# Attention over a context: the weighted sums alone in the odd beats, the rest of TensorE's work in the even ones

### What does this kernel compute?

```python
q = hidden_state @ Wq + bq
k = encoder_hidden_state @ Wk + bk
v = encoder_hidden_state @ Wv + bv
scores = jnp.einsum('bkgld,bksd->bkgls', q, k) * scale + mask     # mask is all 0 here
attn = jax.nn.softmax(scores, axis=-1)
out = jnp.einsum('bkgls,bksd->bkgld', attn, v) -> (b, l, 512)
x = out @ Wo + bo + hidden_state
y = (x - mean(x)) * rsqrt(var(x) + 1e-6) * gamma + beta
```

### What was edited?

Only the offsets move. The weighted sums go from the even to the odd beats (`PV_AT` 10 to 11). TensorE's other tasks, before in even and odd beats alike, stand in the even beats alone, two or three halves or chunks in a row. The lists of the other engines follow: VectorE's `turn` now stands in the beat of `scale`, `add0` in the beat of `back0`, and `add1` and `stats` in even beats.

```diff
-PV_AT = 10
+PV_AT = 11
-PE_WORK = [("mturn3", 16), ("k.0", -15), ("k.1", -15), ("v.0", -14), ("v.1", -13), ("q0.0", -13), ("mturn0", 4),
-           ("q0.1", -11), ("q1.0", -11), ("q1.1", -10), ("q2.0", -9), ("q2.1", -9), ("mturn1", 8), ("vturn", -7),
-           ("q3.0", -7), ("q3.1", -7), ("y0.0", 26), ("y0.1", 27), ("y0.2", 27), ("mturn2", 12), ("y1.0", 29), ("y1.1", 29),
-           ("y1.2", 30), ("y0.3", 31), ("y1.3", 31)]
+PE_WORK = [("mturn3", 16), ("k.0", -16), ("k.1", -16), ("v.0", -14), ("v.1", -14), ("q0.0", -14), ("mturn0", 4), ("q0.1", -12),
+           ("q1.0", -12), ("q1.1", -10), ("q2.0", -10), ("q2.1", -10), ("mturn1", 8), ("q3.0", -8), ("q3.1", -8),
+           ("vturn", -6), ("y0.0", 26), ("y0.1", 26), ("y0.2", 26), ("mturn2", 12), ("y1.0", 28), ("y1.1", 28),
+           ("y1.2", 30), ("y0.3", 30), ("y1.3", 30)]
-ACT_WORK = [("attn0", 16), ("mhigh3", 16), ("x0", -16), ("x1", -15), ("attn1", 20), ("mhigh0", 4), ("k", -12), ("v", -11), ("q0", -9), ("attn2", 24),
-            ("mhigh1", 8), ("q1", -8), ("norm0", 41), ("vturn", -6), ("q2", -6), ("q3", -5), ("attn3", 28), ("mhigh2", 12),
-            ("norm1", 45), ("c0", -18),
-            ("c1", -17)]
+ACT_WORK = [("attn0", 16), ("mhigh3", 16), ("x1", -16), ("k", -15), ("v", -13), ("attn1", 20), ("mhigh0", 4),
+            ("q0", -11), ("attn2", 24), ("mhigh1", 8), ("q1", -9), ("q2", -8), ("norm0", 41), ("q3", -7), ("vturn", -5),
+            ("attn3", 28), ("mhigh2", 12), ("norm1", 45), ("c0", -19), ("c1", -18), ("x0", -17)]
-DVE_WORK = [("top3", 16), ("add0", 32), ("turn1", 17), ("add1", 33), ("scale1", 18), ("back1", 19), ("stats0", 35), ("top0", 4),
-            ("turn2", 21), ("scale2", 22), ("back2", 23), ("stats1", 39), ("top1", 8), ("turn3", 25),
-            ("scale3", 26), ("back3", 27), ("top2", 12), ("turn0", 13), ("scale0", 14), ("back0", 15)]
+DVE_WORK = [("top3", 16), ("add1", 32), ("turn1", 18), ("scale1", 18), ("back1", 19), ("top0", 4), ("stats0", 36),
+            ("turn2", 22), ("scale2", 22), ("back2", 23), ("top1", 8), ("stats1", 40), ("turn3", 26),
+            ("scale3", 26), ("back3", 27), ("top2", 12), ("turn0", 14), ("scale0", 14), ("back0", 15), ("add0", 31)]
```

More of the change, by code:

```diff
@@ L51 @@
-DVE_WORK = [("top3", 16), ("add0", 32), ("turn1", 17), ("add1", 33), ("scale1", 18), ("back1", 19), ("stats0", 35), ("top0", 4),
-            ("turn2", 21), ("scale2", 22), ("back2", 23), ("stats1", 39), ("top1", 8), ("turn3", 25),
-            ("scale3", 26), ("back3", 27), ("top2", 12), ("turn0", 13), ("scale0", 14), ("back0", 15)]
-POOL_WORK = [("c1", -16), ("attn0", 16), ("mlow3", 16), ("x0", -15), ("x1", -14), ("bias", 19), ("attn1", 20), ("mlow0", 4),
-             ("k", -12), ("factors", 40), ("attn2", 24), ("mlow1", 8), ("q0", -8), ("q1", -7), ("gamma0", 42), ("q2", -5),
-             ("attn3", 28), ("mlow2", 12), ("q3", -4), ("gamma1", 45), ("c0", -17)]
@@ L59 @@
-SP_WORK = [("max3", 17), ("resid", 18), ("c", -30), ("x", -28), ("max0", 5), ("k_out", -10), ("mask", -7), ("max1", 9),
+PV_AT = 11
[3 more added lines that the diff above has]
+           ("y1.2", 30), ("y0.3", 30), ("y1.3", 30)]
@@ L60 @@
+POOL_WORK = [("attn0", 16), ("mlow3", 16), ("x0", -16), ("x1", -15), ("k", -14), ("bias", 19), ("attn1", 20), ("mlow0", 4),
+             ("q0", -10), ("attn2", 24), ("mlow1", 8), ("q1", -8), ("factors", 41), ("q2", -7), ("gamma0", 42), ("q3", -5),
+             ("attn3", 28), ("mlow2", 12), ("gamma1", 45), ("c0", -18), ("c1", -17)]
+SP_WORK = [("max3", 17), ("resid", 18), ("c", -30), ("x", -28), ("max0", 5), ("k_out", -11), ("mask", -7), ("max1", 9),
            ("stack_k", -7), ("q_out0", -6), ("stack0", -5), ("max2", 13), ("q_out1", -3), ("stack1", -2), ("out", 47)]
```

### What did one profiled run look like?

How to read it: one execution, slowest core, us unless ns; L and a number is a source line. 1 busy time by engine, 2 the same in 40 slices (tenths; PEclk the granted TensorE clock), 3 DMA queues, 4 the chain that set the end, 5 groups by cost and what they waited for, 6 DMA issues and landing times.

```text
span 657.6 us, 12076 instructions
## 1 busy us (share of the span) xinstructions
PE 600.0 (91%) x3746; PEld 323.9 (49%) x3746; DVE 514.4 (78%) x691; ACT 422.8 (64%) x679; POOL 345.2 (52%) x425
## 2 busy tenths in 40 slices
PE   2448899999999999999999999999999999997973
PEld 2435364645555555555555554646455554542412
DVE  2726777888888888888888888888888878888744
ACT  4214667676767677676867677676767676765551
POOL 5314433475565656474664666464755556543343
PEclk9759899999999999999999999999999999997977
DMA  8983726356382726456462817365563827072011
GB/s 310 297 190 117 174 87 176 124 135 188 100 227 75 190 89 170 156 138 193 106 208 81 230 63 177 128 160 171 129 193 94 229 77 183 31 175 76 35 33 64
DMA packets 58177, 95.05 MB, mean 145 GB/s; under 512 B 13728, under 2 KB 36256, under 8 KB 58144
## 3 DMA queue, kind: packets, MB, share of 16 engines
q1 hardware_dynamic: 58144, 94.66, 50.5%
HBM read 64.23 MB, written 29.36 MB: 142 GB/s over the span
## 4 chain that ended last, share of the span: by engine, by line
PE 87%; DMA 4%; DVE 4%; SPq 2%; ACT 2%; issue 1%; POOL 0%; POOLq 0%; DVEq 0%
PE s_pair L495 26%; PE work_bank L473 23%; PE sum_bank L528 19%; PE work_bank L480 16%; PE turn_bank L540 3%; DMA q_stack<-q_scratch 2%; DVE tops L746 2%; DMA biases<-in_b_qkv 1%; ACT probs L645 1%; PE turn_bank L575 1%; DMA q_scratch<-q_parts 0%; DVE wq_l L826 0%; SPq L254 0%; SPq L255 0%; DVE resid L792 0%
## 5 line engine op out<-in xcount | busy, mean ns | idle before, releaser
L746 DVE TRANSPOSE_TENSOR_REDUCE tops<-s_pair 128x32 f32<-128x1024 f32 x256 | 318.7, 1245 | 100.6 <-PE s_pair L495 91.6
L645 ACT ACTIVATE probs<-s_pair 128x1024 f32<-128x1024 f32 x256 | 262.0, 1024 | 174.5 <-PE s_pair L495 171.8
L495 PE MATMUL s_pair<-q_stack,k_stack 50*128 50x512 f32 (+1 forms) x1024 | 194.3, 453 | 26.0 <-DVE tops L746 12.3
L495 PEld LDWEIGHTS s_pair<-q_stack,k_stack 50*128 50x128 f32 (+1 forms) x1024 | 78.5, 187 | 134.7 <-DVE tops L746 85.2
L528 PE MATMUL sum_bank<-probs,v_ones 128*32 128x512 f32 x1024 | 140.0, 619 | 1.1 <-ACT probs L645 1.1
L401 POOL TENSOR_TENSOR attn_l<-attn,attn_h 128x256 fp32r<-128x256 f32 x64 | 47.1, 736 | 76.7 <-ACT attn_h L675 76.7
L473 PE MATMUL work_bank<-xT_h,wq_h 128*128 128x256 f32 x256 | 78.4, 306 | 4.7 <-DVE wq_l L826 4.7
L444 POOL TENSOR_TENSOR resid<-resid,bo_row 128x1024 f32<-128x1024 f32 x16 | 38.0, 2375 | 65.7 <-DMA resid<-in_x 65.7
L473 PE MATMUL work_bank<-xT_l,wq_h 128*128 128x256 f32 x256 | 72.0, 281 | 0.0
L473 PE MATMUL work_bank<-xT_h,wq_l 128*128 128x256 f32 x256 | 71.9, 281 | 0.0
L473 PEld LDWEIGHTS work_bank<-xT_h,wq_h 128*128 128x128 f32 x256 | 49.0, 191 | 27.7 <-issue 27.4
(11 more groups left out here) (75 smaller groups left out, 774.1 us busy)
## 6 DMA issues: line engine op xcount, KB each, us to landing
q_scratch<-q_parts SPq DMA_DIRECT2D x32, 512.0 KB, 3.9
q_stack<-q_scratch SPq DMA_DIRECT2D x64, 256.0 KB, 4.9
c_full<-in_ctx_cols SPq DMA_DIRECT2D x16, 512.0 KB, 5.3
x_full<-in_x_cols SPq DMA_DIRECT2D x16, 512.0 KB, 5.9
q_stack<-q_scratch SPq DMA_DIRECT2D x64, 128.0 KB, 5.7
resid<-in_x SPq DMA_DIRECT2D x16, 512.0 KB, 4.7
out_y<-normed SPq DMA_DIRECT2D x15, 512.0 KB, 5.8
k_scratch<-k_parts SPq DMA_DIRECT2D x16, 256.0 KB, 2.1
```

The lines of the kernel that those rows point to most:

```text
L495: last = nc.tensor.matmul(dst[:, h, :], k_stack[par][r, grp, st * P:(st + 1) * P], q_stack[par][r, GROUPS * grp + 2 * pair:GROUPS * grp + ...
L645: nc.scalar.activation(probs[:, 2 * (i % 4):2 * (i % 4) + 2, :], s2_pair[:, :, :], ACT.Exp).then_inc(exp_done, 1)
L746: nc.vector.tensor_reduce(tops[:, grp, st, :].rearrange("p (k n) -> p k n", k=2)[:, :, 16 * pair:16 * (pair + 1)], s1_pair[:, :, :].rearra ...
```

### How long did it take before?

| | us |
|---|---|
| median of 3 runs | 667.38 (662.38 to 668.49) |
| the profiled execution, its own time | 659.39 |
| its span | 657.6 |

### Did it help?

Change in run time: +4.8%.

The changed kernel takes 696.57 us (median of 4 runs, 692.71 to 701.67), the kernel before 664.88 (median of 4). The ratio is 1.048, with a 95% interval of 1.039 to 1.057: 32 us slower. The profiled execution took 701.67 us, its span is 699.9. Lines of code stand one lower than before (L745 is the maximum, L494 the scores).

A forecast was written before the change was run, and what follows sets the result against it. TensorE was taken to set the pace, busy without a gap in the full part. Per batch -1.0 + 1.4 = +0.4 us, with lateness up to +1.5, over some 14 batches +6 to +21 us: 677.5 us, range 664 to 690.

The forecast's parts named there:

- the sum: Per full batch: -1.0 + 1.4 = +0.4 us, with lateness up to +1.5; over some 14 full batches +6 to +21 us.
- the maximum's loop: VectorE starts 0.54 us after the scores and takes 1.25, so scores follow one another by 1.84 us at best.
- The direction and its mechanism: Slower: odd beats hold only 1.67 us, so TensorE waits 0.17 in each of 8, 1.4 us back per batch.
- The saving: TensorE's projection halves: each separate piece costs about 0.24 us more; 8 pieces instead of 12 save 1.0 us per batch.
- VectorE's lateness: Up to three beat pairs with transposition and scaling 0.2 us late, plus a moved addition: 0 to 1.1 us per batch.
- an addition moved beside a back-transposition: On VectorE, such an addition was to cost some 0.3 us more, within the 0 to 1.1 us per batch.
- The start and the drain: Both ends of the span: with less TensorE work, they should barely move.

### Why was the prediction wrong in size, though not in direction?

The prediction was 677.5 us, range 664 to 690, on the sum -1.0 us a batch (TensorE's pieces joined) +1.4 (odd beats shorter than the maximum's loop) +0 to 1.1 (VectorE late), over 14 batches. The kernel took 696.57, against 664.88 before. In the full part a batch went from 36.56 to 38.55 us, +2.0, where +0.4 to +1.5 had been forecast. The main cause of the outcome: joining TensorE's pieces saves some 1.4 us a batch, but the short beats it makes wait for the maximum, 1.5 us, which undoes it, and on top come 0.9 us from one ScalarE task that now stands ahead of its data, 0.6 from a late VectorE and 0.3 from two smaller waits.

- **The direction and its mechanism held.** The two pairs of score banks exist once, so the next scores for the maximum can't start before VectorE has read the last. An odd beat with scores and weighted sums alone needs 1.66 us of TensorE and lasts 1.85, since the maximum needs 0.54 + 1.25 and the release. With the maximum cut to half its columns (and two ScalarE tasks moved) seven of the eight odd beats fell to 1.66. At 0.19 us a beat that is 1.5 us for eight, for which 1.4 had been summed. The eighth didn't fall, since another ScalarE task of the change, `q0`, is also one beat ahead of its data and holds it at 1.93.
- **The saving held.** Joining the pieces of projection work was to save 1.0 us a batch. With half of the maximum left out in both kernels, and a wait of 0.68 us on GpSimd's rounding moved away by reordering its list, a batch took 35.41 us against 36.51: 1.1 us saved, with 0.27 us of that hold by `q0` still in it, so the joining itself gave an estimated 1.4. The waits give back more than that.
- **VectorE's lateness came to some 0.6 us a batch of the 0 to 1.1, but mostly not where it was forecast.** Once the two ScalarE tasks were moved a batch took 37.59 us, and without any wait it would have taken an estimated 35.14 (35.41 less the 0.27). Of these 2.4 us of waits 1.5 are the floor, 0.2 GpSimd's rounding in beat 0 and 0.1 the hold by `q0` beyond the floor, which leaves 0.6. The prediction had VectorE late by up to 0.2 in each of three beats with a transposition and a scaling, by a product of 0.86 us (its own terms, 0.54 + 1.25 + 0.67 + 0.21 + 0.86, add to 3.53 and not to 3.6). But 0.86 is the mean of unlike cases. The product takes 0.42 us in beat 2 and 0.9 in beat 6, and the maximum behind it is late by less than 0.1; in beat 10 it takes 1.26 to 1.44 beside a GpSimd instruction, and the maximum behind it, and then the scores, come late, some 0.4 us a batch. Beat 15, where an addition moved beside a back-transposition, is 0.2 over the floor, where 0.3 had been put. Taking ScalarE's normalisation out of beat 9 gave nothing back (685.73 us against 684.46), since VectorE ended that wait as well. The Trainium skill, page "SBUF — State Buffer", section "Who interferes with whom", says that a VectorE instruction with two inputs in SBUF contends with a GpSimd instruction that reads it, and that the port pair the two share is an exclusive lock. The trace agrees in the main: the product takes three times as long there and ends 0.28 us after GpSimd's instruction.
- **The step that failed is the sum, which lists what can hold TensorE's scores and has only VectorE in it.** The other reader of the score banks was not followed: ScalarE's list changed too, and no task in it was compared with the beat in which TensorE now finishes its data. Task `k` (copying k's projection) moved to beat 1, but the semaphore it waits for is raised by the last matmul of v's projection, in beat 2. In ScalarE's order it stands ahead of the exponential of beat 2, so that exponential starts 2.4 us after its scores are ready, and TensorE's second scores of beat 3 wait 0.79 us. **This hold is what the prediction missed: with that one task a beat later, and all else as changed, the kernel took 684.46 us, 12 us less**; a batch fell from 38.55 to 37.64, which is +1.1 over before and inside the +0.4 to +1.5 forecast. In the kernel before, the same task moved ahead of its data, with nothing else touched, cost 15 us (677.89 against 663.26, a batch 1.1 us longer).
- **The start and the drain, which were to barely move, moved as well.** In the profile with `k` a beat later, whose span is 21.5 us over that of the kernel before (679.1 against 657.6), batches 1 to 14 account for 13.7 of it, the first batch for 4.3 (37.9 us instead of 33.6) and the last for 3.9 (37.7 instead of 33.8). The last batch ran at a lower granted clock, 0.70 instead of 0.90 (third number from the right; first the kernel before, then the one with `k` later):

```profile
588.00:622.00 34.00, 27.71 (x154) 10.10 (x152) 28.53 (x40) 18.90 (x25) 12.66 (x17) 0.90 0.23 57
...
605.00:645.00 40.00, 35.76 (x160) 13.11 (x158) 31.06 (x43) 20.28 (x27) 12.61 (x17) 0.70 0.21 58
```

So the 32 us of the outcome are 12 of the hold by `k` and 20 of the rest, the larger part. Of those 20 some 15 are the +1.1 us in 14 batches, and the rest, less surely, the two ends. How much of the ends is the change and how much the clock stays open: in the changed kernel's own profile, 5 us above its median, the first batch took 46.2 us at a granted clock of 0.50 (below).

The Trainium skill, page "Perfetto Trace Analysis", section "Tensor Engine Instruction (MATMUL, LD_WEIGHTS)", states that ScalarE, VectorE and GpSimd execute strictly first in, first out. The trace agrees: between 362.5 and 365.0 ScalarE does nothing, though from 363.3 on the scores for its next exponential lie ready.

### What carries over to other kernels?

When work is regrouped on the engine that sets the pace, check every task of the other engines against the new place of the instruction that raises its semaphore (here the end of v, not the end of k), and look at what stands behind that task in the same engine: a task one beat ahead of its data cost 12 us of 697. A second one cost almost nothing while the short beats waited for the maximum anyway (1.92 us against 1.85), and 0.27 us a batch once they didn't: a hold can lie hidden under another wait. And before pooling work into long and short beats, compare the short beat with the longest loop through a buffer that exists once: below it (1.66 against 1.85 us) the saved time turns into waits, and the long beats don't shrink to pay for it.

### What of the hardware was not expected

- The fill ran at either level of TensorE's clock in profiles of nearly the same program. From 50 to 60 us the granted clock (third number from the right) was 0.50 in the kernel after and 0.97 in that with `k` a beat later, and the first batch took 46.2 and 37.9 us. With `norm0` later as well it was 0.50 and 46.2 us again. In the kernel after TensorE did nothing from 35 to 40 us, in the one with `k` later it was busy for 1.01 us there. The first lines below are of the kernel after, from 35 to 40 and from 50 to 60 us:

```profile
35.00:40.00 5.00, 0.00 (x0) 0.00 (x0) 0.00 (x0) 0.00 (x0) 0.00 (x0) 0.50 0.90 195
...
50.00:60.00 10.00, 7.30 (x28) 4.93 (x28) 4.37 (x5) 0.97 (x4) 5.15 (x3) 0.50 0.34 124
```

and this one of the kernel with `k` later:

```profile
50.00:60.00 10.00, 6.31 (x42) 4.55 (x40) 6.26 (x6) 1.80 (x5) 5.53 (x4) 0.97 0.17 62
```

  At 1.2 GHz TensorE ran 28 matmuls in 7.30 busy us of these 10, at nearly 2.4 GHz 42 in 6.31, though not the same ones. Which level comes, no run here isolates, and neither how much of the longer first batch is the clock and how much late data.
- VectorE's product of 128x256 took 0.42 us alone and 1.26 us beside GpSimd's 1.29 us product: three times as long, and on the path once its beat was full. With `norm0` later it took 1.44, and TensorE's scores waited 0.50 us for the maximum behind it.
